# Attention and expert mixture on eight cores: order of the first loads, the lag of the half-scores, four warm matmuls, and the place of two selections

## The edit

The first image's loads are followed by the two weights that are needed first (for V, and the identity), under a semaphore of their own; the second image's loads come behind these, and the other weights last, waited for only ahead of slot `UNIT` on TensorE. `score_half` follows `difference` at a distance of one instead of two. Ahead of differences 6, 9, 12 and 15 stands one warm matmul into the small bank. The last two selections are issued behind the third search of slot `UNIT` instead of ahead of that slot.

```diff
+WARM_AT = (6, 9, 12, 15)
...
+        FIRST_WEIGHTS = ((wv_sb, wv), (identity, ident))
+        WEIGHTS = ((wp_sb, wp), (gw_sb, gw), (w1_sb, w1), (b1_sb, b1), (w2_sb, w2),
                    (b2_sb, b2))
...
-            for b in range(OWN):
-                load_image(b, x)
+            load_image(0, x)
+            for dst, src in FIRST_WEIGHTS:
+                sp.dma_start(dst[:], src).then_inc(w_first, 16)
+            load_image(1, x)
             for dst, src in WEIGHTS:
                 sp.dma_start(dst[:], src).then_inc(w_in, 16)
...
-                pe.wait_ge(w_in, W_ALL)
+                pe.wait_ge(w_first, 16 * len(FIRST_WEIGHTS))
                 do_jobs(UNIT - 2)
-                for n in range(SHARED + 2):
+                for n in range(SHARED + 1):
+                    if n in WARM_AT:
+                        pe.wait_ge(misc_out, number["v", 0, 0] + 1)
+                        keep_warm(1, MISC)
                     if n < SHARED:
                         difference(n)
-                    if n >= 2:
-                        score_half(n - 2)
+                    if n:
+                        score_half(n - 1)
...
                 do_jobs(FIRST_MAX)
-                for n in range(SELECT_AHEAD + 1, len(SELECT_ORDER)):
-                    select_q(n)
+                pe.wait_ge(w_in, W_ALL)
                 for slot in range(UNIT, SLOTS):
...
                         if a is not None:
                             score_t(a, j)
+                        if (slot, j) == (UNIT, HG - 2):
+                            for n in range(SELECT_AHEAD + 1, len(SELECT_ORDER)):
+                                select_q(n)
...
-                dve.wait_ge(w_in, W_ALL)
+                dve.wait_ge(w_first, 16 * len(FIRST_WEIGHTS))
                 nc.vector.tensor_reduce(unit_rows[:], identity[:]...
```

More of the change, by code:

```diff
@@ L338, in attention_mixture_kernel @@
         queue_next = nc.dram_tensor("queue_next", (OTHERS - OWN, C, N), F32).ap()
-        w_mean, w_qk, w_in = fixed("w_mean"), fixed("w_qk"), fixed("w_in")
+        w_mean, w_qk, w_first, w_in = fixed("w_mean"), fixed("w_qk"), fixed("w_first"), fixed("w_in")
         key_ones, v_zero, set_up, chain_s = fixed("key_ones"), fixed("v_zero"), fixed("set_up"), fixed("chain_s")
@@ L384, in attention_mixture_kernel @@
         PIECES = ((1, 0), (1, 1), (0, 0), (0, 1))
-        WEIGHTS = ((wv_sb, wv), (identity, ident), (wp_sb, wp), (gw_sb, gw), (w1_sb, w1), (b1_sb, b1), (w2_sb, w2),
+        FIRST_WEIGHTS = ((wv_sb, wv), (identity, ident))
+        WEIGHTS = ((wp_sb, wp), (gw_sb, gw), (w1_sb, w1), (b1_sb, b1), (w2_sb, w2),
                    (b2_sb, b2))
```

## The program it belongs to

```python
x = x + attention(_gn(x), w_qkv, w_proj, b_proj)   # 8 heads of 12, 1024 tokens, full softmax
x = x + experts(_gn(x), gate_w, gate_b, w1, b1, w2, b2)

# attention
attn = jnp.einsum('bhnd,bhmd->bhnm', q, k) * SCALE
attn = jax.nn.softmax(attn, axis=-1)
out = jnp.einsum('bhnm,bhmd->bhnd', attn, v)       # then the projection and its bias

# experts (E = 4, K = 2): an expert counts wherever any token of the whole batch chose it
scores = jax.nn.softmax(x_flat @ gate_w + gate_b, -1)
top_v, top_i = jax.lax.top_k(scores, K)
top_w = jax.nn.softmax(top_v, -1)
present = (top_i[:, :, None] == jnp.arange(e)[None, None, :]).any(0)
coef = jnp.einsum('ke,kbhw->ebhw', present, wmap)  # wmap: top_w by position
y = w2 @ relu(w1 @ x + b1) + b2, per expert; out = sum over experts of y * coef
```

## Baseline

| | |
|---|---|
| median of 3 runs | 258.67 us (257.43 to 259.27) |
| profiled execution, its own time | 258.96 us |
| its span, slowest core (all cores) | 257.1 us (252.6 to 257.1) |
| TensorE matmul busy | 245.6 us (96%), 1306 instructions |
| VectorE busy | 192.3 us (75%) |
| ScalarE busy | 166.8 us (65%) |
| GpSimd busy | 50.6 us (20%) |
| chain that ended last | PE 85%, DVE 9%, DMA 2% |
| granted clock, slices of 6.4 us | 9999959999 in the first ten, 9 in all others |

### One profiled run, no edit

One profiled execution on the slowest core, in us unless ns is written; L12 is line 12 of the kernel. 1 busy time (PEld: TensorE's weight loads), 2 busy tenths in 40 slices (PEclk: granted clock), 3 DMA queues, 4 the chain that ended last, 5 costly groups with the idle time before them and its releaser, 6 DMA issues.

```text
span 257.1 us, 3788 instructions; the slowest of 8 cores (252.6 to 257.1 us)
## 1 busy us (share of the span) xinstructions
PE 245.6 (96%) x1306; PEld 88.9 (35%) x1306; DVE 192.3 (75%) x413; ACT 166.8 (65%) x338; POOL 50.6 (20%) x66
## 2 busy tenths in 40 slices
PE   5899999999999999999999999999999999999981
PEld 1244533233433333232333323233333523234550
DVE  3558849998887898879999987889897243546772
ACT  2399745777776776766778766677877776722520
POOL 6073049708601100400020040002000300000300
PEclk9999959999999999999999999999999999999999
DMA  6425431403580250100000010000001000000202
GB/s 135 93 37 90 124 94 46 137 3 93 128 225 17 85 180 23 44 4 0 0 2 5 3 42 3 0 0 4 3 3 43 4 0 0 0 3 0 61 5 68
DMA packets 8093, 11.60 MB, mean 45 GB/s; under 512 B 3636, under 2 KB 5236, under 8 KB 7708
## 3 DMA queue, kind: packets, MB, share of 16 engines
q1 hardware_dynamic: 7600, 11.17, 17.0%
q10 hardware_dynamic: 468, 0.12, 0.3%
HBM read 7.75 MB, written 2.70 MB: 41 GB/s over the span
## 4 chain that ended last, share of the span: by engine, by line
PE 85%; DVE 9%; DMA 2%; issue 1%; ACT 1%; ACTq 0%; DVEq 0%
PE ps L894 22%; PE ps L870 20%; PE ps L855 20%; PE ps L668 4%; PE ps L804 3%; DVE hm L1447 3%; PE ps L775 2%; DMA place<-in_ident 2%; PE ps L645 2%; PE ps L730 2%; PE ps L744 2%; PE ps L695 2%; PE ps L768 1%; PE ps L719 1%; DVE X L1290 1%
## 5 line engine op out<-in xcount | busy, mean ns | idle before, releaser
L1149 ACT ACTIVATE probs<-ps 128x512 f32<-128x512 f32 x256 | 131.4, 607 | 43.5 <-PE ps L855 43.5
L1447 DVE TENSOR_REDUCE hm<-ps 128x1 f32<-128x512 f32 x224 | 137.5, 680 | 21.5 <-PE ps L870 21.1
L855 PE MATMUL ps<-Qs,Ks 111*128 111x512 bf16 x256 | 91.8, 380 | 0.0
L870 PE MATMUL ps<-Ks,Qs 108*128 108x512 bf16 x224 | 85.1, 387 | 0.9 <-DVE X L1290 0.6
L894 PE MATMUL ps<-probs,V 128*32 128x512 f32 x512 | 62.0, 599 | 0.0
L870 PEld LDWEIGHTS ps<-Ks,Qs 108*128 108x128 bf16 x224 | 22.0, 99 | 56.3 <-DVE hm L1447 33.6
L855 PEld LDWEIGHTS ps<-Qs,Ks 111*128 111x128 bf16 x256 | 24.9, 98 | 32.0 <-ACT probs L1149 12.4
L1565 POOL TENSOR_TENSOR mparts<-mts,ones 16x128 bf16<-16x128 f32 x16 | 6.3, 391 | 138.3 <-ACT mts L1055 137.7
L894 PEld LDWEIGHTS ps<-probs,V 128*32 128x32 f32 x512 | 13.1, 109 | 29.5 <-issue 15.2
L1281 DVE CUSTOM_DVE_ANT_0 probs<-ps,probs 128x512 f32<-128x512 f32 x16 | 10.2, 688 | 3.8 <-ACT probs L1096 2.3
L675 PE MATMUL ps<-Qs 32*128 32x512 f32 x32 | 11.5, 633 | 0.0
(11 more groups left out here) (130 smaller groups left out, 179.3 us busy)
## 6 DMA issues: line engine op xcount, KB each, us to landing
Qs<-q_scratch SPq DMA_DIRECT2D x18, 144.0 KB
Ks<-k_scratch SPq DMA_DIRECT2D x6, 288.0 KB
Ks<-k_first_scratch SPq DMA_DIRECT2D x4, 288.0 KB
q_scratch<-parts_all SPq DMA_DIRECT2D x3, 288.0 KB, 9.3
X<-in_x SPq DMA_DIRECT2D x4, 192.0 KB, 4.1
den<-r_scratch SPq DMA_DIRECT2D x3, 256.0 KB
Ks<-parts_all SPq DMA_DIRECT2D x8, 72.0 KB
k_scratch<-parts_all SPq DMA_DIRECT2D x3, 192.0 KB, 2.4
```

The lines of the kernel that those rows point to most:

```text
L855: mm = pe.matmul(ps[:, bank, n * queries:(n + 1) * queries], Ks[0:ROWS, b, g, j, kt * P:(kt + 1) * P], Qs[0:ROWS, b, half, g, j, tile * P: ...
L870: pe.matmul(ps[:, bank_of("search", m), :], Qs[0:PAIRS, b, half, g, h, qt * P:(qt + 1) * P], Ks[0:PAIRS, b, g, h, kh * HALF:(kh + 1) * HAL ...
L1149: nc.scalar.activation(probs[:, a % PROB_BUFS, j, :], ps[:, SCORE_BANKS[HG * a + j], :], ACT.Exp, scale=SCALE).then_inc(exp_done, 1)
L1447: nc.vector.tensor_reduce(hm[u % 2][:, h, qt, kh:kh + 1], ps[:, bank_of("search", n), :], AX.X, ALU.max).then_inc(max_done, 1)
```

## Timing with the edit

Slower: a run takes 1.1% more time than it did.

The changed kernel takes 261.41 us in the median against 258.45 us for the kernel before beside it: a ratio of 1.0107 (95% interval 1.0084 to 1.0130), 1.1% slower. One of its four executions took 290.97 us, with the cores of one die slowed by a lower clock, as happens now and then to any kernel on eight cores; such executions are in none of the ratios.

The account below looks back on a forecast made before the run. TensorE was taken to bound the kernel after 42 us. Gains of 0.7 + 0.3 + 0.2 less 0.3 for warm matmuls make 0.9 us; with 1.9 us of clock, 258.67 us becomes 255.9 us, range 253.2 to 258.7 us.

Parts of the forecast that it names:

- Where the kernel is bound: Whole kernel: TensorE bounds it after the first 42 us, so time is won only by doing earlier work sooner.
- The selections: Two last selections, moved behind the first searches: searches start at once, TensorE still does the selections; 0.2 us gained.
- The clock: Slowest core's half speed, 32.5 to 38 us: even chance most cores regain full clock; 3.1 us whole, 1.9 us counted.
- half of the clock's share: Likeliest gain from restored TensorE clock, as the slowest core counts: entered in the forecast as 1.9 us.
- The warm matmuls: Search stage, where every third difference waits about 0.5 us for ScalarE: at most 0.1 us each, 0.3 us in the sum.
- The lag of one: Early searches: half-score comes a difference sooner, VectorE no longer waits 0.31 us at each; search stage ends 0.7 us earlier.
- The loads: Start of kernel: second image's loads leave the way, so VectorE's small placement load may land some 0.3 us earlier.
- The stated way to the other side: Early search stage: another half-speed stretch, the old one kept, and warm matmuls holding up ScalarE; about 260.5 us.

## Afterwards

### Why the prediction was wrong

255.9 us was predicted, 0.52 for faster by over 1%, and 261.4 us measured, 1.1% slower. The main cause is the place of the two last selections. That move alone took the kernel to 261.13 us, 1.0104 of the kernel before; taking it out of the change brought 1.0107 down to 1.0025. The second cause is the four warm matmuls. Put together step by step: the new order of the loads and the lag of one gave 0.9962 (1.0 us won), the warm matmuls on top 1.0025 (1.6 us lost), the moved selections on top 1.0107 (2.1 us lost).

- Where the kernel is bound: right. From the first attention product on, the slowest cores of both kernels take 214.7 and 214.8 us, and the difference is made ahead of it.
- The selections, "let those start at once, but TensorE still has to do them, so 0.2 us" gained: this step failed, in sign and size. The first search of slot `UNIT` didn't start at once, as it waits for VectorE's copy of an earlier selection. The two selections had filled that wait. Moved, TensorE stood 0.82 us ahead of the searches, ScalarE's copies and the second image's normalisation came later, and the projections waited for them: 1.4 us on a core with full clock (from ScalarE's copy of the first unit's maxima to the first attention product 8.02 us before, 9.43 us after). The sum counted TensorE's work and not who waits for its result. Its 2.21 us for the two were taken at a clock that fell only within them; at full clock they take 1.53 us.
- The clock, a gain of 1.9 us as the likeliest: failed. The half speed behind 31 us didn't shrink but grew, from at most 6.8 us on a core to 10.2 us on two, and the slowest core's mean clock fell from 0.985 to 0.975 (a third of that fall is half speed at the very end, which cost nothing). The moved selections brought this: every kernel that had them had cores with a mean clock under 0.978 in the executions compared, and no other kernel had one, the kernel before included. The warm matmuls ended 5 us ahead of the gap in front of the first search; beside the moved selections they did hold some clock (4 of 24 cores under 0.978 with them, 45 of 80 without), but less than they cost. The term was also added up wrongly: "half of the clock's share" of 3.1 us is 1.55 us and not 1.9, which would have made 256.2 us.
- The warm matmuls, "at most 0.1 us each": this step failed too. They cost the search stage 0.43 us each: without them it took 12.05 us instead of 13.78, and with the selections in their old place the kernel took 257.97 us without them and 259.44 us with them. The 0.5 us gap in which they were put was idle time of the weight loads alone; the matmuls of the differences had only 0.2 us of idle time ahead of them in the whole stage. And ScalarE stood 0.24 us behind the next difference already. The warm matmul, 128 rows high among ones 32 rows high, began only as those ahead ran out, and the next difference 0.32 us behind it, so ScalarE's wait for TensorE rose from 0.7 to 2.4 us over the stage.
- The lag of one, 0.7 us gained: it gained nothing. It shortened the stage by 0.40 us without the warm matmuls (12.45 to 12.05), since VectorE's waits for the half-scores did go (1.5 us over the stage) but its waits for ScalarE's ReLU grew (2.3 to 3.2 us). The same 0.4 us came back between the end of the stage and ScalarE's copy of the maxima (2.20 to 2.61 us), as the maxima's turn on TensorE comes behind the V product and selections, which didn't come sooner. Loads with the lag took 0.9962 of the kernel before, loads alone 0.9958.
- The loads, 0.3 us gained: right in mechanism, too small. Alone they took the kernel to 257.52 us, ratio 0.9958, about 1.1 us. VectorE's wait for the small placement load, 0.57 to 2.19 us over the cores, was gone on seven of eight, and what follows it came 1.2 us sooner in the mean. Only the wait on one core had been read (2.19 us), and discounted to a seventh of it.
- The stated way to the other side, 260.5 us by an early half-speed stretch, the old one kept, and warm matmuls that hold up ScalarE: the old stretch was kept and ScalarE was held up, but no profile with the lag of one shows the early stretch, and the largest loss, by the selections, wasn't in the sum. That 260.5 us lies near the measured time is partly luck.

What stays open: why half speed begins on some cores and not on others. Cores that run the same instructions within 2 us of each other had none, 3.4, 6.8 or 10.2 us of it. How the selections' loss splits into waits and half speed is known only roughly: 1.4 us of waits at full clock, read on one core, as no core kept full clock in the other kernels with the move; with the move alone the stretch to the first attention product grew by 2.1 us in the mean of all cores, and the kernel's time by 2.5 us.

### What to carry to other kernels

Before an operation is moved behind another, look at what the other waits for and whether the first had filled that wait; and at who waits for the result of the one that is moved. A gap of the engine in front isn't free room as long as the engine behind it stands too: price an insertion by the wait of the consumer, and look for the gap in the rows of the matmuls, not in those of the weight loads. Where cores differ, cut the span at events that all have, and take a core with full clock in both kernels to see what the order alone costs.

### What the runs showed of the hardware

- A 128-row bf16 matmul among 32-row float32 matmuls cost the search stage 0.43 us (12.05 us without four of them, 13.78 us with), where it runs 0.39 us by its own row.
- Half speed came in stretches of 3.4, 6.8 and 10.2 us, also while TensorE was recorded as busy all the time (5.50 of 5.50 us on core 4 of the kernel before, 4.00 of 4.00 us on a core with the move of the selections alone).
- The eight profiles show half speed beginning between 17 and 22 us on 7 of the 32 cores of the four kernels with the lag of two, and on none of the 32 with the lag of one. Where it occurred it cost the search stage 1.4 to 1.6 us. That is one profile of each kernel; that the lag is the reason isn't shown, and the time of the slowest core doesn't show it.
- An order change in one DMA queue took up to 2.19 us of wait off a 1.1 KB load that another engine had issued.
